# Queries and keys laid out by dimension, seven transfers to a head group, and the first maxima between the gated unit's rounds

**Profile.** One profiled execution on the slowest core, in us unless ns is written; L12 is line 12 of the kernel. 1 busy time (PEld: TensorE's weight loads), 2 busy tenths in 40 slices (PEclk: granted clock), 3 DMA queues, 4 the chain that ended last, 5 costly groups with the idle time before them and its releaser, 6 DMA issues.

```text
span 1890.7 us, 22658 instructions
## 1 busy us (share of the span) xinstructions
PE 1310.7 (69%) x7296; PEld 572.5 (30%) x7296; DVE 1373.6 (73%) x1769; ACT 887.8 (47%) x909; POOL 884.2 (47%) x478
## 2 busy tenths in 40 slices
PE   5578999999997899999654473844728447274433
PEld 3233333333334577676210120201202012020101
DVE  6486777777733323333079989899898898999997
ACT  2205555566574232333356373563735637355342
POOL 5410000000001000000088889889788878888985
PEclk9898999999998699999775585866758567696766
DMA  5540110120000000000252523325243252422420
GB/s 169 127 97 13 34 27 15 24 33 0 1 2 1 25 17 17 22 17 8 73 199 100 211 70 145 128 96 211 70 177 111 90 202 70 167 109 94 190 78 11
DMA packets 56666, 153.61 MB, mean 81 GB/s; under 512 B 8901, under 2 KB 16630, under 8 KB 56294
## 3 DMA queue, kind: packets, MB, share of 16 engines
q1 hardware_dynamic: 56602, 152.80, 24.4%
HBM read 127.80 MB, written 24.77 MB: 81 GB/s over the span
## 4 chain that ended last, share of the span: by engine, by line
DVE 14%; PE 11%; ACT 9%; issue 9%; POOL 8%; DMA 2%; SPq 0%; DVEq 0%; POOLq 0%; ACTq 0%
DVE m_decay L1521 9%; PE m_aside L1184 5%; POOL xn L1434 4%; DVE early L1521 3%; ACT m_decay L1380 2%; POOL early L1434 2%; DVE m_prod L1541 1%; DMA m_du_rep<-du_scr 1%; PE m_aside L1211 1%; ACT L1380 1%; POOL m_prod L1444 1%; PE m_aside L1219 1%; PE m_aside L1202 1%; POOL m_soft L1450 1%; PE m_y L1242 1%
## 5 line engine op out<-in xcount | busy, mean ns | idle before, releaser
L1434 POOL TENSOR_TENSOR xn<-m_du_rep,m_b_rep 128x1024 f32<-128x1024 f32 x171 | 410.4, 2416 | 378.9 <-DMA m_du_rep<-du_scr 334.5
L1252 PE MATMUL m_y<-m_prod,m_ysel 128*32 128x512 f32 x1024 | 203.7, 939 | 368.2 <-DVE m_prod L1541 368.2
L1380 ACT ACTIVATE m_decay<-m_delta_rep,m_neg_a 128x1024 f32<-128x1024 f32 x256 | 284.8, 1116 | 345.2 <-DVE m_prod L1541 305.6
L628 ACT ACTIVATE c_probs<-c_pst 128x1024 f32<-128x1024 f32 x256 | 262.2, 1024 | 167.3 <-PE c_pst L517 167.3
L1521 DVE TENSOR_TENSOR_SCAN m_decay<-m_decay,xn 128x1024 f32<-128x1024 f32 x128 | 292.8, 2287 | 22.8 <-ACT m_decay L1380 19.6
L1541 DVE TENSOR_TENSOR m_prod<-m_decay,m_c_rep 128x1024 f32<-128x1024 f32 x192 | 234.8, 1223 | 31.2 <-PE m_y L1252 12.3
L657 DVE CUSTOM_DVE_ANT_0 c_junk<-c_pmax,c_window 128x512 bf16<-128x512 f32 x256 | 177.1, 692 | 98.0 <-PE c_pmax L470 89.8
L1434 POOL TENSOR_TENSOR early<-m_du_rep,m_b_rep 128x1024 f32<-128x1024 f32 x85 | 205.7, 2420 | 27.4 <-DVE m_decay L1521 23.1
L470 PE MATMUL c_pmax<-c_kpack,c_qpack 114*128 (+1 forms) x512 | 197.7, 393 | 27.7 <-DVE c_mx L657 15.2
L1252 PEld LDWEIGHTS m_y<-m_prod,m_ysel 128*32 128x32 f32 x1024 | 35.7, 147 | 531.4 <-DVE m_prod L1541 406.7
L987 DVE SCALAR_TENSOR_TENSOR gate<-e_py,e_gates,gate 128x128 f32<-128x128 f32 x272 | 76.6, 344 | 157.8 <-PE e_py L863 157.8
(11 more groups left out here) (168 smaller groups left out, 1533.5 us busy)
## 6 DMA issues: line engine op xcount, KB each, us to landing
m_delta_rep<-delta_scr SPq DMA_DIRECT2D x64, 512.0 KB, 6.9
m_du_rep<-du_scr SPq DMA_DIRECT2D x64, 512.0 KB, 7.7
m_b_rep<-bc_scr SPq DMA_DIRECT2D x32, 512.0 KB, 5.4
m_c_rep<-bc_scr SPq DMA_DIRECT2D x32, 512.0 KB, 6.2
delta_scr<-m_delta SPq DMA_DIRECT2D x16, 512.0 KB, 2.6
du_scr<-m_soft SPq DMA_DIRECT2D x16, 512.0 KB, 3.0
c_qpack<-parts_scr SPq DMA_DIRECT2D x72, 64.0 KB
c_kpack<-parts_scr SPq DMA_DIRECT2D x72, 64.0 KB
```

The costliest lines, as they stand in the source:

```text
L628: act.activation(probs[:, j % 8, :], pst[:, j % 2, :], ACT.Exp).then_inc(s["exp_done"], 1)
L1252: mm = pe.matmul(y[D_PER * j:D_PER * (j + 1), cut(n)], ysel[:, :], prod[:, (QUADS * Q + j) % RING_P, cut(n)], start=False, stop=True, skip ...
L1380: act.activation(decay[:, U % 2, :], delta_rep[:, r, :], ACT.Exp, scale=neg_a[:, K // BATCH % 2, p:p + 1]).then_inc(s["exp_done"], 1)
L1434: pool.tensor_tensor(drive[U % 3], du_rep[:, r, :], b_rep[:, sg, :], ALU.mult).then_inc(s["drive_done"], 1)
```

**Old kernel.**

| | before |
|---|---|
| median of 3 runs | 1898.36 us (1887.19 to 1899.28) |
| the profiled execution's own time | 1892.62 us |
| its span | 1890.7 us |
| granted TensorE clock, mean | 0.813 of full speed |
| PE busy | 1310.7 us (69%) |
| DVE busy | 1373.6 us (73%) |
| ACT busy | 887.8 us (47%) |
| POOL busy | 884.2 us (47%) |
| DMA moved | 153.61 MB in 56666 packets |
| `c_qpack<-parts_scr` and `c_kpack<-parts_scr` | 72 transfers of 64.0 KB each |

**Computes.**

```python
xn = _layernorm(x)
q, k, v = heads(xn @ qkv_w.T)                      # 16 heads of 8 dimensions
q, k = q*cos + rotate_half(q)*sin, k*cos + rotate_half(k)*sin
attn = q @ k.T * SCALE + minimum(pos_k - pos_q, 0) * slopes * 8.0
s = (softmax(attn) @ v) @ proj_w.T + proj_b
g = silu((silu(xn @ wg.T) * (xn @ wu.T)) @ wd.T)   # the gated unit, hidden width 384
x = x + s * g
# then the second block:
x = x + state_space_layers(_layernorm(x)) * silu(experts(_layernorm(x)))
```

**Modification.** The columns of the query and key weights, and the rotation table, are ordered by head group, dimension and head, instead of head and dimension; the bias rows by row and head. Four heads of one dimension are then 8 KB in a row in DRAM. A query part is loaded three times over by one transfer with a broadcast source, the three key parts by one transfer, and all bias rows by one: 7 transfers a group for 21. The first group and its ring slot's constants have a semaphore of their own and are issued ahead of the other slots' constants. From the fifth gated round on, three maximum tiles stand behind each round's matmuls (24 of 64); the other 40 stay between the down projections. The wait for the first group stands ahead of the maxima of round 4.

```diff
-        LOADS = 9 + 9 + 3
+        LOADS = 3 + 3 + 1
+        EARLY, EARLY_TILES = 4, 3
...
-        def load_group(q, g, ring):
-            for z, pack in enumerate((qpack, kpack)):
-                for i in range(3):
-                    for j in range(3):
-                        src = parts_scr[z, (i, j)[z]].rearrange("b (g h d) t -> (b g) d h t", g=HEAD_GROUPS, d=HEAD_DIM)
-                        r0 = HEAD_DIM * (3 * i + j)
...
-                        q.dma_start(dst, src).then_inc(s["pack_loaded"], 16)
+        def load_group(q, g, ring, loaded):
+
+            rows = lambda pack, r0, n: pack[r0:r0 + n, bass.ds(ring, 1)].rearrange("r o h t -> r (o h t)")
             for i in range(3):
...
+                r0 = 3 * HEAD_DIM * i
+                src = parts_scr[0, i].rearrange("b (g d h) t -> (b g) d (h t)", g=HEAD_GROUPS, d=HEAD_DIM)
+                src = src[bass.ds(g, 1)].to_broadcast([3, HEAD_DIM, HEADS_PER_GROUP * SEQ])
+                q.dma_start(rows(qpack, r0, 3 * HEAD_DIM), src).then_inc(loaded, 16)
+                src = parts_scr[1].rearrange("j b (g d h) t -> j (b g) d (h t)", g=HEAD_GROUPS, d=HEAD_DIM)
+                src = src[:, bass.ds(g, 1)].rearrange("j o d x -> j (o d) x")
+                q.dma_start(rows(kpack, r0, 3 * HEAD_DIM), src).then_inc(loaded, 16)
+            src = bias_scr[:, bass.ds(g, 1)].rearrange("i o r h k -> i (o r) (h k)")
+            q.dma_start(rows(kpack, PAIR_ROWS, BIAS_ROWS), src).then_inc(loaded, 16)
+
+        def load_next(q, g, ring):
+            load_group(q, g, ring, s["pack_loaded"])
+            q.wait_ge(s["pack_loaded"], g * (16 * LOADS))
             q.sem_inc(s["sp_begun"], 1)
...
-            for r in range(RING):
-                sp.dma_start(qpack[PAIR_ROWS:MAX_ROW, r], d["bias_queries"]).then_inc(s["ones_loaded"], 16)
-                sp.dma_start(kpack[MAX_ROW:PACK_ROWS, r], d["ones_rows"]).then_inc(s["ones_loaded"], 16)
-            for g in range(RING):
-                load_group(sp, g, g)
+            def constants(r, loaded):
+                sp.dma_start(qpack[PAIR_ROWS:MAX_ROW, r], d["bias_queries"]).then_inc(loaded, 16)
+                sp.dma_start(kpack[MAX_ROW:PACK_ROWS, r], d["ones_rows"]).then_inc(loaded, 16)
+
+            constants(0, s["first_loaded"])
+            load_group(sp, 0, 0, s["first_loaded"])
+            for r in range(1, RING):
+                constants(r, s["ones_loaded"])
+            for g in range(1, RING):
+                load_next(sp, g, g)
             load_ahead(sp, ahead)
...
-            pe.wait_ge(s["gtri_loaded"], 32)
-            pe.wait_ge(s["ones_loaded"], 16 * 2 * RING)
-            pe.wait_ge(s["pack_loaded"], 16 * LOADS)
+                if r >= EARLY:
+                    if r == EARLY:
+                        pe.wait_ge(s["gtri_loaded"], 32)
+                        pe.wait_ge(s["first_loaded"], 16 * (2 + LOADS))
+                    for tile in range((r - EARLY) * EARLY_TILES, (r - EARLY + 1) * EARLY_TILES):
+                        max_tile(pe, 0, tile, first=True)
+            done = (KH * N - EARLY) * EARLY_TILES
+            left = lambda t: done + (64 - done) * t // TILES
...
-                    turn_max(pe, 0, 0, 55)
-                for tile in range(4 * t, 4 * t + 4):
-                    max_tile(pe, 0, tile, first=True, turned=1 if tile == 56 else None)
+                    turn_max(pe, 0, 0, left(t))
+                for tile in range(left(t), left(t + 1)):
+                    max_tile(pe, 0, tile, turned=1 if t == 14 and tile == left(t) + left(t) % 2 else None)
...
-            pe.wait_ge(s["pack_loaded"], 2 * (16 * LOADS))
+            pe.wait_ge(s["ones_loaded"], 16 * 2 * (RING - 1))
+            pe.wait_ge(s["pack_loaded"], 16 * LOADS)
...
                 dve.tensor_tensor(hT[:, m, n * HALF:(n + 1) * HALF], act_gate[:, r % 2, :], pgu[:, r % 2, 1, :],
                                   ALU.mult).then_inc(s["gu_read"], 1)
-            maxima(dve, 0, first=True)
+                if r >= EARLY:
+                    maxima(dve, 0, (r - EARLY) * EARLY_TILES, (r - EARLY + 1) * EARLY_TILES, first=True)
+            maxima(dve, 0, (KH * N - EARLY) * EARLY_TILES, 64, first=True)
...
-        bias_scr = dram("bias_scr", (3, GROUPS, HEADS_PER_GROUP, BIAS_R, SEQ), BF16)
+        bias_scr = dram("bias_scr", (3, GROUPS, BIAS_R, HEADS_PER_GROUP, SEQ), BF16)
...
+    by_dim = np.arange(DIM).reshape(HEAD_GROUPS, HEADS_PER_GROUP, HEAD_DIM).transpose(0, 2, 1).reshape(DIM)
...
-         "w_qkv": np.ascontiguousarray(np.stack([q, q[swap], k, k[swap], v]).transpose(2, 0, 1)),
+         "w_qkv": np.ascontiguousarray(np.stack([q[by_dim], q[swap][by_dim], k[by_dim], k[swap][by_dim], v]).transpose(2, 0, 1)),
```

More of the change, by code:

```diff
@@ L176, in _ @@
                         g0 = b * HEAD_GROUPS + 2 * hh
-                        sp.dma_start(bias_scr[i, g0:g0 + 2].rearrange("g h r k -> (g h r) k"),
+                        sp.dma_start(bias_scr[i, g0:g0 + 2].rearrange("g r h k -> (g r h) k"),
                                      kbp[:, i, hh, :]).then_inc(stored, 16)
@@ L288, in attention @@
 def attention(nc, whole, d, v_all, tri_all, s8, parts_scr, bias_scr, o_all, columns, w_ffn, mix_gate, stored, ahead):
-    names = ("pack_loaded", "ones_loaded", "scores_ready", "exp_done", "pv_done", "o_copied", "v_ready", "v_fixed",
+    names = ("pack_loaded", "first_loaded", "ones_loaded", "scores_ready", "exp_done", "pv_done", "o_copied", "v_ready", "v_fixed",
              "maxs_ready", "maxs_free", "center_done", "neg_ready", "neg_done", "neg_step", "split_a", "split_b", "m_turned",
@@ L329, in attention @@
         pdown = po[:, :].rearrange("p (i c) -> p i c", i=2)
-        LOADS = 9 + 9 + 3
+        LOADS = 3 + 3 + 1
+        EARLY, EARLY_TILES = 4, 3
         AHEAD = 4
-        def load_group(q, g, ring):
-            for z, pack in enumerate((qpack, kpack)):
-                for i in range(3):
-                    for j in range(3):
-                        src = parts_scr[z, (i, j)[z]].rearrange("b (g h d) t -> (b g) d h t", g=HEAD_GROUPS, d=HEAD_DIM)
-                        r0 = HEAD_DIM * (3 * i + j)
-                        src = src[bass.ds(g, 1)].rearrange("o d h t -> (o d) h t")
-                        dst = pack[r0:r0 + HEAD_DIM, bass.ds(ring, 1)].rearrange("d o h t -> d (o h) t")
-                        q.dma_start(dst, src).then_inc(s["pack_loaded"], 16)
-            for i in range(3):
[L344 to L348, removed]
+        def load_group(q, g, ring, loaded):
+            rows = lambda pack, r0, n: pack[r0:r0 + n, bass.ds(ring, 1)].rearrange("r o h t -> r (o h t)")
+            for i in range(3):
+                r0 = 3 * HEAD_DIM * i
[10 more added lines that the diff above has]
+            q.wait_ge(s["pack_loaded"], g * (16 * LOADS))
             q.sem_inc(s["sp_begun"], 1)
@@ L386, in _ @@
                 sp.sem_inc(s["sp_begun"], 1)
-                load_group(sp, g + RING, g)
+                load_next(sp, g + RING, g)
                 store_a(g + 2)
@@ L484, in second_pass @@
             if ahead >= 1:
-                pe.wait_ge(s["pack_loaded"], (g + 2) * (16 * LOADS))
+                pe.wait_ge(s["pack_loaded"], (g + 1) * (16 * LOADS))
             for j in range(32):
@@ L492, in second_pass @@
                     if j == 30:
-                        pe.wait_ge(s["pack_loaded"], (g + 3) * (16 * LOADS))
+                        pe.wait_ge(s["pack_loaded"], (g + 2) * (16 * LOADS))
                 else:
@@ L635, in _, with maxima @@
             copy_sums(GROUPS - 1)
-        def maxima(dve, g, first=False):
-            for n in range(64):
+        def maxima(dve, g, n0, n1, first=False):
+            for n in range(n0, n1):
                 h, qt, half = n // 16, n // 2 % 8, n % 2
@@ L660, in maxima @@
                     dve.tensor_reduce(mx[:, n // 2, half:half + 1], pmax[:, n % 2, :], AX.X, ALU.max).then_inc(s["maxs_free"], 1)
+            if n1 < 64:
+                return
             dve.wait_ge(s["maxs_free"], g * 64 + 64)
@@ L671, in _ @@
                                   ALU.mult).then_inc(s["gu_read"], 1)
-            maxima(dve, 0, first=True)
+                if r >= EARLY:
+                    maxima(dve, 0, (r - EARLY) * EARLY_TILES, (r - EARLY + 1) * EARLY_TILES, first=True)
+            maxima(dve, 0, (KH * N - EARLY) * EARLY_TILES, 64, first=True)
             with dve.Fori(1, GROUPS) as g:
-                maxima(dve, g)
+                maxima(dve, g, 0, 64)
 def project_and_mix(nc, whole, d, ident, o_all, x, mix_gate, w_proj, bias, loaded):
@@ L1612, in layout @@
     q, k, v = w[0:DIM], w[DIM:2 * DIM], w[2 * DIM:]
+    by_dim = np.arange(DIM).reshape(HEAD_GROUPS, HEADS_PER_GROUP, HEAD_DIM).transpose(0, 2, 1).reshape(DIM)
+    slopes = np.asarray(a["L0_attn_slopes"]).reshape(2, 2, 1, HEADS_PER_GROUP)
     m = {"x": np.asarray(a["L0_attn_x"]).reshape(TOK, DIM),
-         "w_qkv": np.ascontiguousarray(np.stack([q, q[swap], k, k[swap], v]).transpose(2, 0, 1)),
```

(7 more changed lines are left out.)

**Predicted.** It took a series of rounds, load wait, maxima and store wait to bound the stretch; the second pass starting near 139 us instead of 146.5 us saves 7 us, from 1898.36 us to 1891 us, range 1879 to 1900 us.

**After the run.** The edit cost 0.73% of the run time.

The changed kernel took 1905.72 us (median of 12 runs, 1897.02 to 1918.52) against 1891.08 us for the kernel before (12 runs, 1881.27 to 1900.16). The ratio is 1.0073, interval 1.0049 to 1.0098: slower, by 13.8 us at this ratio (14.6 us between the two medians). The forecast was counted from 1898.36 us, the median of the first three runs; its 1891 us is the median that twelve runs of the kernel before have.

What follows compares the result with a forecast made beforehand.

Steps and rivals of the forecast that it cites:

- the rate of the loads: First head group's loads: 1848 KB at about 107 KB per us, landing at 81 us, about 78 us with longer rows.
- the store: Before the second pass: maxima ready at 133.2 us, store issued at 142.61 us behind loads; shorter loads should remove the wait.
- the 136 us at which it had the maxima end: First group's maxima: eight rounds take 28 us, the other 40 tiles about 30 us, ending near 136 us.
- The rounds: Gated rounds with three maxima: about 3.5 us each, eight take 28 us, against about 14 us without maxima.
- The 1.03 us that VectorE stood idle: Gated rounds before the change: VectorE idle 1.03 us beside a 0.69 us product; a maximum takes 0.69 us.
- The later groups' loads: Loads after the first group: fewer transfers, but under a full group of work, so given no gain.
- The 33 us for the last 40 maxima and the way to the second pass: After the gated rounds: 40 tiles take about 30 us, the second pass follows some 3 us later.
- The path named as the strongest against the forecast: Gated rounds at low clock take 4.5 us each, loads land at 81 us: second pass at 150 us, time 1902 us.

**Why the prediction was wrong.**

**The main cause.** The change was slower because its seven larger transfers ran on about three of the sixteen DMA engines: a head group of the same 1488 KB took 22 us to load, against 13 to 17 us in one trace of the kernel before and 15, 18 and 23 us in a second. SyncE loads four groups one after the other, each waited for, and only then issues the store of the first group's maxima, which the second pass needs. SyncE was through with the four loads at 151.5 us, in place of 137.6 and 140.7 us in the two traces of the kernel before. So the second pass of attention started at 160.4 us in place of 146.5 and 149.6 us, and all that follows moved with it. The mean busy share of the DMA engines shows it (0.17 to 0.18, or 2.7 to 2.9 engines, against 0.49 to 0.51, or 8), and an edit of the order alone shows it to be the cause: with the same bytes, the same 8 KB rows and the same schedule, but a count of 8 (14 for the bias) outermost in place of 3, the share was 0.43 to 0.50, the third and fourth group took 12.3 us each, SyncE was through at 117.5 us, and the ratio to the kernel before went from 1.0073 to 0.9973.

The Trainium skill's page "DMA: Bandwidth & Descriptors" has this rule, in "Why a DMA increments its semaphore by 16 and not by 1": a transfer from SyncE's queue uses the largest number of engines up to 16 that divides the slowest count of both access patterns. Its "Rules for kernel authors" name the very case, an outermost broadcast of c copies, that stays on at most c engines. The traces agree, 3 and 8 by the counts against 2.7 to 2.9 and about 8 by the shares.

**The step that failed first: the rate of the loads.** The prediction took 107 KB per us from the old transfers, allowed a little more for longer rows, and had the first group land at 78 us after constants issued at 63.7 us, some 14 us. In the changed kernel this took 25.4 us. Fewer and larger transfers were read as at least as fast; the old rate was that of 8 engines, and the new access pattern did not keep them. With the count of 8 outermost the landing took 18.7 us, near the 17.3 us that the old rate itself gives, but not by the way that the prediction took. It let only the 1848 KB count that are issued up to the end of the first group. By its landing 2.9 MB had moved, in the changed kernel (115 GB/s over 25.3 us) as with 8 outermost (155 GB/s over 18.7 us): constants or loads issued behind the group had moved beside it. So all transfers together were no slower here than the 111 GB/s before; the group's own were, and the later groups of the changed kernel, alone in the queue, moved at 69 to 74 GB/s. What the transfers beside the first group cost it no run separates.

**The step that followed from it: the store.** The prediction saw that the copied maxima waited for SyncE and expected shorter loads to take the wait away. That reading was right and the sign of the change was not: the wait went from 9.4 us to 12.0 us. Nor was the chain of loads added up: the bytes of the four groups and their constants, 7392 KB, did not shrink, and at the prediction's own 107 KB per us from 63.7 us they end at 132.8 us (an estimate); with the 5.0 us of loads for later stages behind them the store is issued at 137.8 us, behind the 136 us at which it had the maxima end. With the first stores issued ahead of the fourth group's loads and of those for later stages, nothing else changed, the second pass started 8.9 us sooner and the ratio was 1.0025. One trace also undersized this wait before the change: in a second trace of the kernel before it was 18.4 us, and a 4.5 us earlier start of the whole stretch was lost in it.

**The rounds.** A gated round with three maxima was put at 3.5 us and took 4.13 us, eight of them were put at 28 us and took 33.0 us. The chain was the right one, the next matmuls behind the third tile, but a round's four matmuls take 1.72 us, and beside the 2.7 us of VectorE the 3.5 us leave 0.8 us for them. The 1.03 us that VectorE stood idle in each round before was not free time: PE was busy through the rounds then, 22 to 23 us for twelve, and each buffer that PE now waits for makes the round longer. Three maxima cost 2.41 us there (4.13 less 1.72), 0.80 us each, more than the 0.69 us that a maximum takes. With the quick loads, taking the maxima out of the rounds let the second pass start 11.0 us sooner, at 133.6 us, and brought the ratio to 0.9934. Most of that is not the price of the maxima but of the place of the wait: with maxima from the fifth round on, TensorE stood 7.9 us for the first group with seven rounds still to do, and without them these rounds ran while the group loaded. With the slow loads it changed nothing, 160.7 us against 160.4 us, since SyncE's chain ended later than either. So the rounds' misjudged size did not make the measured loss; it would have mattered only once the loads were right.

**What held.** The later groups' loads lay under a full group of work, as forecast: after the second pass begins, the stores of the maxima follow at the same distances (from the first to the last group's second store 398.3 us, 397.6 us before). The 33 us for the last 40 maxima and the way to the second pass held too: 33.9 us where the store did not wait behind loads. The path named as the strongest against the forecast, a landing at 81 us and rounds of 4.5 us giving 1902 us, had late loads and slow rounds, but not the store behind the loads, which was the larger part (8.9 us of the 12.3 us by which the second pass started later than the mean of the two traces before).

**What stays open.** With about 3 engines busy the loads moved 69 to 74 GB/s, with about 8 and the same rows 114 to 137 GB/s, less than in proportion; no run separates the reasons, and none used 16 engines for these transfers.

**What to carry to other kernels.**

Before merging transfers, look at the outermost count of both access patterns and at the DMA share in the stretch: 21 transfers on 8 engines loaded most groups faster than 7 on 3 (13 to 18 us, one 23 us, against 22 us), and 7 on 8 faster than both (12.3 us). Where one queue waits for each load before it issues the next thing, what stands behind the loads inherits their sum, so a short store that a whole stage waits for belongs ahead of loads that are needed later. An engine's idle time in a loop is room for more work only if what it waits for is not itself kept busy by the loop: 24 maxima put into rounds that TensorE filled cost 0.80 us each, against 0.69 us of work. Moving work forward moves its waits too: the wait for the first group held back seven rounds that did not need it, 7.9 us.

**What the runs showed of the hardware.**

A transfer of 24 rows of 8 KB took SyncE 0.73 to 0.93 us to issue, one of 32 rows of 2 KB about 0.34 us (3.04 us for nine), so seven for 21 saved less issue time than their number says: 5.7 us against 9.6 us for the first group. While the first group was still loading (its first maximum is at 84.13 us), four issues of the second group grew to 2.14 to 2.43 us each in the changed kernel's timeline:

```profile
68.39 0.75 SPq L345 DMA_DIRECT2D c_kpack<-parts_scr  x1
69.19 2.38 SPq L342 DMA_DIRECT2D c_qpack<-parts_scr  x1
71.61 2.43 SPq L345 DMA_DIRECT2D c_kpack<-parts_scr  x1
```

With the count of 8 outermost the same four issues took 0.69 us each. In a second trace of the kernel before, the third group's load took 23.1 us and the fourth 18.0 us at the usual share of 0.51 (67 and 85 GB/s); the other loads behind the first group took 13.4 to 16.8 us in the two traces. Why is not known.
